# A graph layer with experts on one core: quads placed by a plan that counts GpSimd's splits, projections that ask for fewer edge sums, queries of group two in group one, and the experts' last bias in one pass

**Profile.** How to read it: one execution, slowest core, us unless ns; L and a number is a source line. 1 busy time by engine, 2 the same in 40 slices (tenths; PEclk the granted TensorE clock), 3 DMA queues, 4 the chain that set the end, 5 groups by cost and what they waited for, 6 DMA issues and landing times.

```text
span 925.3 us, 14209 instructions
## 1 busy us (share of the span) xinstructions
PE 808.1 (87%) x4677; PEld 618.9 (67%) x4677; DVE 522.6 (56%) x1740; ACT 384.2 (42%) x882; POOL 437.1 (47%) x453
## 2 busy tenths in 40 slices
PE   2597797999999999788578999989999999898996
PEld 1254454675766657556456677778888888888896
DVE  6554354355464555536746764755755855657644
ACT  1343243334333423222043544455555455455563
POOL 3487777577777777787887777500000000000000
PEclk9999897999999999899779999999999999999999
DMA  8723753233333334425223334200001001000000
GB/s 191 234 85 91 255 154 105 78 105 103 104 103 107 103 106 122 126 72 183 88 84 106 102 103 146 77 1 23 18 1 40 1 1 39 1 19 1 2 16 17
DMA packets 41059, 76.69 MB, mean 83 GB/s; under 512 B 8279, under 2 KB 26359, under 8 KB 40988
## 3 DMA queue, kind: packets, MB, share of 16 engines
q0 software_dynamic: 18816, 51.41, 19.2%
q1 hardware_dynamic: 21824, 23.77, 8.8%
q10 hardware_dynamic: 348, 0.60, 0.3%
HBM read 66.15 MB, written 9.60 MB: 82 GB/s over the span
## 4 chain that ended last, share of the span: by engine, by line
PE 56%; POOL 16%; DVE 14%; issue 7%; DMA 4%; ACT 2%; SPq 1%; ACTq 0%; DVEq 0%; POOLq 0%
POOL msg L650 12%; PE ps_row L720 12%; PE ps_big L720 11%; PE ps_big L816 7%; PE ps_agg L728 4%; PE ps_agg L833 4%; PE ps_row L823 4%; DVE h_hl L1344 3%; POOL ew_hl L667 2%; PE ps_big L772 2%; PE ps_row L797 2%; PE ps_tr L850 2%; DMA msg<-xn_rows,srcT 2%; PE ps_agg L720 2%; PE ps_att L850 1%
## 5 line engine op out<-in xcount | busy, mean ns | idle before, releaser
L650 POOL DMA_INDIRECT msg<-xn_rows,srcT x392 | 386.2, 985 | 133.3 <-issue 114.9
L1344 DVE TENSOR_TENSOR h_hl<-h_whole,h_hl 128x500 fp32r<-128x500 f32 (+1 forms) x168 | 100.5, 621 | 76.6 <-ACT h_whole L1027 57.0
L720 PE MATMUL ps_row<-ew_hl,h_hl 128*125 128x256 f32 x900 | 122.8, 290 | 14.2 <-DVE h_hl L1344 14.1
L720 PEld LDWEIGHTS ps_row<-ew_hl,h_hl 128*125 128x125 f32 x900 | 113.9, 188 | 26.2 <-issue 22.5
L1026 ACT ACTIVATE h_hl<-ps_big,eb_sb 128x500 fp32r<-128x500 f32 (+1 forms) x146 | 93.7, 642 | 86.2 <-PE ps_big L720 80.6
L720 PE MATMUL ps_big<-h_hl,ew_hl 128*128 128x500 f32 (+1 forms) x504 | 112.1, 371 | 3.5 <-DVE h_hl L1344 3.5
L720 PEld LDWEIGHTS ps_big<-h_hl,ew_hl 128*128 128x128 f32 x504 | 89.6, 188 | 15.3 <-issue 5.6
L833 PE MATMUL ps_agg<-msg,onehot 128*32 128x256 f32 x784 | 64.1, 399 | 33.4 <-DMA msg<-xn_rows,srcT 33.1
L1027 ACT ACTIVATE h_whole<-ps_big,eb_sb 128x500 f32<-128x500 f32 (+1 forms) x146 | 92.8, 635 | 0.0
L720 PE MATMUL ps_big<-x_hl,ew_hl 128*128 128x500 f32 (+1 forms) x372 | 90.4, 392 | 0.3
L1352 DVE SCALAR_TENSOR_TENSOR resid<-ps_row,gates_all,resid 125x256 f32<-125x256 f32 x150 | 72.3, 482 | 28.7 <-PE ps_row L720 25.1
(11 more groups left out here) (230 smaller groups left out, 1138.3 us busy)
## 6 DMA issues: line engine op xcount, KB each, us to landing
msg<-xn_rows,srcT POOLq DMA_INDIRECT x392
ew_raw<-in_ew SPq DMA_DIRECT2D x18, 256.0 KB, 4.2
xn_columns<-xnT SPq DMA_DIRECT2D x5, 625.0 KB, 11.0
resid<-in_x SPq DMA_DIRECT2D x5, 560.0 KB
out_rows<-resid SPq DMA_DIRECT2D x4, 500.0 KB
xn_rows<-xn_rows SPq DMA_DIRECT2D x3, 560.0 KB
xn_slab<-xn_columns SPq DMA_DIRECT2D x3, 500.0 KB, 4.2
xn_slab<-xn_columns SPq DMA_DIRECT2D x3, 375.0 KB, 3.6
```

Source lines behind the costliest of these rows:

```text
L650: nc.gpsimd.indirect_dma_start(out=msg[:, place, :], out_offset=None, in_=xn_dram[:, :], in_offset=bass.IndirectOffsetOnAxis(ap=srcT[:, q ...
L720: last = nc.tensor.matmul(out, w, x, start=(k == 0), stop=(k == len(steps) - 1))
L1344: nc.vector.tensor_tensor(out=hl[:, 1, m, 0:w], in0=whole[:, 1, m, 0:w], in1=hl[:, 0, m, 0:w].bitcast(F32), op=ALU.subtract).then_inc(lo, 1)
```

**Old kernel.**

- median of 3 runs: 928.89 us
- the profiled execution, its own time: 927.5 us
- its span: 925.3 us
- PE busy: 808.1 us (87%)
- VectorE (DVE) busy: 522.6 us (56%)
- ScalarE (ACT) busy: 384.2 us (42%)
- GpSimd (POOL) busy: 437.1 us (47%)
- mean granted TensorE clock: 0.968

**Computes.**

```python
xn = layernorm(x)
# graph part
nb  = segment_sum(edge_w[:, None] * xn[src], dst, 3125)
o   = xn @ w_self.T + nb @ w_neigh.T
gnn = o / max(norm(o), 1e-12)
# linear attention and its MLP
Q, K, v = elu(xn @ Wq) + 1, elu(xn @ Wk) + 1, xn @ Wv / N
msg = attention_by_sums(Q, K, v) @ Wm          # sums over all nodes, 8 heads of 32
msg = layernorm(msg, g1, b1)
mix = xn + layernorm(relu(concat(xn, msg) @ W1) @ W2, g2, b2)
x = x + gnn + mix
# experts
f = layernorm(x)
p = softmax(relu(f @ rw1 + rb1) @ rw2 + rb2)
w, i = top_k(p, 2);  w = softmax(w)
y = relu(relu(f @ ew1 + eb1) @ ew2 + eb2) @ ew3 + eb3   # for each expert
return x + sum over the two chosen experts of w * y
```

**Modification.** The plan of the quads adds 2.35 us to a quad's landing for each split that GpSimd has done behind the quads before it; as the place of the splits hangs on the order, the order is made twice. A projection J of slab s waits for the window sums of the quads that reach its last node plus 3 (before: for all quads ahead of it in the list, and at least 5 more than reach it). The four query steps of group two move from the second round to behind the first group's statistics (S). The last bias of the experts is held in 18 rows (high part, low part, high part), the gates in 18 matching columns (high, high, low), so that one fp32r matmul replaces an fp32 one over 128 padded rows; VectorE makes the parts, and the padding and its memsets go.

```diff
-        yield from of("* Q2 Q3 * A0 A1 ... T4 M3 M4 * S * * N0 N1 N2 N3 N4", 0, None)
+        yield from of("* Q2 Q3 * A0 A1 ... T4 M3 M4 * S", 0, None)
+        yield from of("Q0 * Q1 Q2 * Q3", 1, None)
+        yield from of("* N0 N1 N2 N3 N4", 0, None)
         for g in range(NG - 1):
-            yield from of("H0 Q0 H1 Q1 * Q2 H2 Q3 H3 * A0 A1 T0 H4 ...", g + 1, g)
+            yield from of("H0 H1 * H2 H3 *" if g == 0 else "H0 Q0 H1 Q1 * Q2 H2 Q3 H3 *", g + 1, g)
+            yield from of("A0 A1 T0 H4 ...", g + 1, g)
...
-        return NQ if s == NS - 1 else min(NQ, -(-last * E // (N * QE)) + 5)
+        return NQ if s == NS - 1 else min(NQ, -(-last * E // (N * QE)) + 3)
...
+        def landed():
+            done = 0
+            for k in range(q):
+                done += sum(1 for _ in range(2) if done < 3 * NX and k >= split_after[done // 3])
+            return 43.0 + 5.05 * (q + 1) + 4.5 + 2.35 * done
+
         def due(slack):
-            return q < NQ and t >= 43.0 + 5.05 * (q + 1) + 4.5 + slack
+            return q < NQ and t >= landed() + slack
...
-                while q < quads_needed(step[1]):
+                while q < min(quads_needed(step[1]) + 1, NQ):
+                    t = max(t, landed()) + COST["G"]
                     yield ("G", q)
-                    q, t = q + 1, max(t, 43.0 + 5.05 * (q + 1) + 4.5) + COST["G"]
+                    q += 1
...
-    ORDER = tuple(with_quads())
+    first_order = tuple(with_quads((NQ,) * NX))
+    ORDER = tuple(with_quads([quads_before(step, first_order) + 1 for step in FREED_BY]))
+    SPLIT_AFTER = [quads_before(step, ORDER) + 1 for step in FREED_BY]
...
-    ADDED = [NQ if s == NS - 1 else max(quads_before(("J", s, 0)) - 1, 0) for s in range(NS)]
+    ADDED = [quads_needed(s) for s in range(NS)]
...
-        b3_sb = sb("b3_sb", [128, D])
+        b3_raw = sb("b3_raw", [3 * NX, D])
+        b3_hl = sb("b3_hl", [3 * NX, D], F32R)
+        b3_low = sb("b3_low", [128, 2])
...
-        gate_pad = sb("gate_pad", [ER, ST, 128])
-        gates_col = sb("gates_col", [128, SW])
+        gate_hi = sb("gate_hi", [TR, ST, NX], F32R)
+        gate_pad = sb("gate_pad", [ER, ST * 3 * NX])
+        gates_col = sb("gates_col", [3 * NX, SW], F32R)
...
-                        last = nc.tensor.transpose(bank[:, t * TR:(t + 1) * TR], gate_pad[0:TR, t, :], ident[0:TR, 0:TR])
+                        last = nc.tensor.transpose(bank[0:3 * NX, t * TR:(t + 1) * TR], gate_pad[0:TR, t * 3 * NX:(t + 1) * 3 * NX],
+                                                   ident[0:TR, 0:TR])
...
-                    nc.tensor.matmul(bank[0:TR, 0:D], gates_col[:, t * TR:(t + 1) * TR], b3_sb[:, :], start=True, stop=True
+                    pe.wait_ge(s_b3, 1)
+                    nc.tensor.matmul(bank[0:TR, 0:D], gates_col[:, t * TR:(t + 1) * TR], b3_hl[:, :], start=True, stop=True
...
+                        ln.link(nc.vector.tensor_copy(b3_hl[:, :], b3_raw[:, :]))
...
+                        ln.link(nc.vector.tensor_tensor(out=gate_hi[:, 0:n, :], in0=o1, in1=o2, op=ALU.add))
...
+                        nc.vector.tensor_copy(pad[:, :, 0, :], hi)
+                        nc.vector.tensor_copy(pad[:, :, 1, :], hi)
+                        ln.link(nc.vector.tensor_tensor(out=pad[:, :, 2, :], in0=gates_all[:, t0:t0 + n, :], in1=hi,
+                                                        op=ALU.subtract))
```

More of the change, by code:

```diff
@@ L166, in of @@
                     yield from slab_step(token, 0)
-        yield from of("* Q2 Q3 * A0 A1 T0 A2 T1 M0 * A3 T2 M1 A4 T3 M2 * T4 M3 M4 * S * * N0 N1 N2 N3 N4", 0, None)
+        yield from of("* Q2 Q3 * A0 A1 T0 A2 T1 M0 * A3 T2 M1 A4 T3 M2 * T4 M3 M4 * S", 0, None)
+        yield from of("Q0 * Q1 Q2 * Q3", 1, None)
+        yield from of("* N0 N1 N2 N3 N4", 0, None)
         for g in range(NG - 1):
-            yield from of("H0 Q0 H1 Q1 * Q2 H2 Q3 H3 * A0 A1 T0 H4 A2 T1 M0 * A3 T2 M1 H5 A4 T3 M2 * T4 M3 H6 M4 * S H7 "
+            yield from of("H0 H1 * H2 H3 *" if g == 0 else "H0 Q0 H1 Q1 * Q2 H2 Q3 H3 *", g + 1, g)
+            yield from of("A0 A1 T0 H4 A2 T1 M0 * A3 T2 M1 H5 A4 T3 M2 * T4 M3 H6 M4 * S H7 "
                           "P0 * P1 * N0 P2 N1 P3 * N2 P4 N3 N4 R", g + 1, g)
@@ L218, in quads_needed, with with_quads @@
         last = (SLABS[s][0] + SLABS[s][1]) * TR
-        return NQ if s == NS - 1 else min(NQ, -(-last * E // (N * QE)) + 5)
-    def with_quads():
+        return NQ if s == NS - 1 else min(NQ, -(-last * E // (N * QE)) + 3)
+    def with_quads(split_after):
         t, q = 34.0, 0
+        def landed():
[3 more added lines that the diff above has]
+            return 43.0 + 5.05 * (q + 1) + 4.5 + 2.35 * done
         def due(slack):
-            return q < NQ and t >= 43.0 + 5.05 * (q + 1) + 4.5 + slack
+            return q < NQ and t >= landed() + slack
         for step in planned():
@@ L243, in with_quads, with quads_before @@
             t += cost(step)
-    ORDER = tuple(with_quads())
+    def quads_before(step, order):
+        return sum(1 for other in order[:order.index(step)] if other[0] == "G")
+    FREED_BY = (("T", NG - 1, TG - 1), ("N", NG - 1, TG - 1), ("H", NG - 1, 2 * H1 - 1), ("H", NG - 1, 2 * H1 - 1),
+                ("H", NG - 1, 2 * H1 - 1), ("R", NG - 1, 0))
+    first_order = tuple(with_quads((NQ,) * NX))
+    ORDER = tuple(with_quads([quads_before(step, first_order) + 1 for step in FREED_BY]))
+    SPLIT_AFTER = [quads_before(step, ORDER) + 1 for step in FREED_BY]
     NTH, COUNT = {}, {}
@@ L284, in gps_layer_kernel @@
         held[bank] = step
-    def quads_before(step):
-        return sum(1 for other in ORDER[:ORDER.index(step)] if other[0] == "G")
-    ADDED = [NQ if s == NS - 1 else max(quads_before(("J", s, 0)) - 1, 0) for s in range(NS)]
+    ADDED = [quads_needed(s) for s in range(NS)]
+    assert all(ADDED[s] < quads_before(("J", s, 0), ORDER) for s in range(NS - 1))
     REACHED = tuple((lo, hi, (SLABS[s][0] + SLABS[s][1]) * TR if s >= 0 else 0)
                     for s, lo, hi in zip(range(-1, NS), [0] + ADDED, ADDED + [NQ]) if hi > lo)
-    FREED_BY = (("T", NG - 1, TG - 1), ("N", NG - 1, TG - 1), ("H", NG - 1, 2 * H1 - 1), ("H", NG - 1, 2 * H1 - 1),
-                ("H", NG - 1, 2 * H1 - 1), ("R", NG - 1, 0))
-    SPLIT_AFTER = [quads_before(step) + 1 for step in FREED_BY]
     assert max(SPLIT_AFTER) + NX < NQ
@@ L432, in gps_layer_kernel @@
         reach = at("reach", [1, NQ], AFTER + 5120 + 1600 + 512)
-        win_iota_i = gate_pad[:, 0, 0:WIN].bitcast(I32)
+        win_iota_i = gate_pad[:, 0:WIN].bitcast(I32)
         ps_agg = pb("ps_agg", [128, 2, 512])
@@ L461, in gps_layer_kernel @@
                                                            sem("s_placed"), sem("s_add"))
-        s_z, s_bd = sem("s_z"), sem("s_bd")
+        s_z, s_bd, s_b3 = sem("s_z"), sem("s_bd"), sem("s_b3")
         s_el, s_norm1, s_h2done = sem("s_el"), sem("s_norm1"), sem("s_h2done")
@@ L552, in _ @@
             sp.dma_start(rw1_raw[:, 1, :, :], chunked(rw1)).then_inc(s_rw1, 16)
-            sp.wait_ge(s_ident, 3)
             for t, w in ((ws_sb[:, :, :], chunked(w_self_t)), (wn_sb[:, :, :], chunked(w_neigh_t)),
-                         (rb1_sb[:, :], rb1c), (rw2_sb[:, :], rw2), (b3_sb[0:NX, :], eb3),
+                         (rb1_sb[:, :], rb1c), (rw2_sb[:, :], rw2), *((b3_raw[k * NX:(k + 1) * NX, :], eb3) for k in range(3)),
                          (eb_sb[:, 0, :, :], eb1c), (eb_sb[:, 1, :, :], eb2c)):
@@ L614, in _ @@
             nc.gpsimd.iota(place_i[:, :], pattern=[[1, 1]], base=0, channel_multiplier=1).then_inc(s_place, 1)
-            nc.gpsimd.memset(b3_sb[:, :], 0.0).then_inc(s_ident, 1)
             for e in range(NX):
@@ L842, in _ @@
                     n = tile_of(s, t)
-                    pe.wait_ge(s_wffn, 16 * 7)
+                    pe.wait_ge(s_wffn, 16 * 9)
                     pe.wait_ge(s_add, ADDED[s])
@@ L1020, in _ @@
                     n = SLABS[s][1] * TR
-                    nc.scalar.copy(gates_col[:, 0:n], bank[:, 0:n]).then_inc(s_ev["g"], 1)
+                    nc.scalar.copy(gates_col[:, 0:n], bank[0:3 * NX, 0:n]).then_inc(s_ev["g"], 1)
                 elif kind == "E":
@@ L1086, in _ @@
             dve.sem_inc(s_spill, 1)
-            p.add(nc.vector.memset(gate_pad[:, :, :], 0.0))
             p.add(nc.vector.memset(zr[:, :, :], 0.0))
@@ L1196, in _ @@
                                                    in1=b2_bc[:, :].unsqueeze(1).broadcast_to([TR, TG, D]), op=ALU.add))
+                    if g == NG - 1:
+                        dve.wait_ge(s_wffn, 16 * 9)
+                        ln.add(nc.vector.tensor_scalar(b3_low[:, 0:1], place_f[:, :], float(NX), None, ALU.is_ge))
+                        ln.add(nc.vector.tensor_scalar(b3_low[:, 1:2], place_f[:, :], float(2 * NX), None, ALU.is_lt))
+                        ln.link(nc.vector.tensor_copy(b3_hl[:, :], b3_raw[:, :]))
```

(18 more changed lines are left out.)

**Effect.** The kernel now needs 3.0% less time.

The changed kernel takes 899.07 us (median, 898.96 to 902.38) against 928.06 us for the kernel before on the same chips: a ratio of 0.9696, with a 95% interval of 0.9663 to 0.9728, so 29 us less.

What follows compares the result with a forecast made beforehand. The prediction took TensorE to bound the kernel, 808 of 925 us busy and nearly gapless after 520 us. Its terms summed 10 + 5 + 2 + 3 + 8 - 4 = 24 us, giving 905 us, 892 to 920 in 8 of 10 cases.

Steps and rivals of the forecast that it cites:

- sign: Whole kernel: faster with chance 0.89, same 0.06, slower 0.05.
- the place of the gain: TensorE: wins in the gaps before 520 us, and by taking TensorE work away later.
- The plan: Quads placed before their messages land stop TensorE for 33.1 us; counting the weight splits gets about 10 us back.
- The second limit, VectorE's chain: In 450 to 470 us VectorE, busy 9.3 and 9.0 of 10 us, is the next limit (last layer norm, router).
- The looser wait of the projections: Second slab's projection waits 6.5 us for a window sum it doesn't need; about 5 us come back.
- The clock: With fewer gaps the granted clock, 0.67 and 0.50 in the 450 to 470 us windows, stays higher: 2 us.
- The queries of group two in the first group: They fill TensorE's 4.8 us wait for the first layer norm; their exponentials delay ScalarE's next evictions: 3 us gained.
- The bias: 25 products take 13.2 us as 50 instructions, 3.4 us as 25; with loads 8 us saved, all in the dense part.
- The costs: Displaced quads, three more VectorE operations a slab and the bias preparation cost 4 us.
- The way to a slower kernel: Late quads hold the four-message ring, GpSimd stops, splits come late, first slab's experts wait: about 935 us; slower 0.05.

**Why the prediction was right, and where its terms were off.**

The prediction said 905 us, 892 to 920; the kernel takes 899.1 us against 928.1 us. Time, sign and the place of the gain (the gaps ahead of 520 us) were right. The main cause is the plan of the quads. A quad is one step of TensorE with the messages of 4 x 128 edges, which GpSimd gathers; the plan now counts the expert weights that GpSimd splits in between, and so places fewer quads ahead of the router steps of the first two slabs (a slab is 4 or 3 of the 25 tiles of nodes; the attention takes them in 5 groups of 5). With the splits struck from the plan, and all else as changed, the kernel takes 923.5 us, 24.5 us more; the plan put alone into the kernel before takes 18.8 us off. With the changed order kept and only the splits on GpSimd moved back to their old places it takes 901.3 us, which the spread of the runs doesn't set apart from 899.1 us, so it is the place of the quads on TensorE that counts.

- **The plan, "about 10 of the 33.1 us back": the right cause at about half its size.** The step that failed was to price the plan by TensorE's waits for messages, 33.1 us. They fell by only 7.4 us, to 25.7. In the stretch from the fifth group's norms to the second slab's router product they are about the same with the plan and without it (12.2 and 13.0 us), and yet the stretch is 32.9 us shorter with it (134.43 against 167.28 us). A quad that stands early also spends its own work, 1.3 us at full clock (11 quads in 14.4 us), ahead of the steps that VectorE's chain needs; 14.9 of the 32.9 us are such work. The granted clock is lower there (0.86 against 0.94 over the stretch), and the same other steps are busy 9.3 us longer; 8.7 us are idle time of all kinds. That quads taken later cost time later was foreseen: the following stretch, with ten more of them, got 14.5 us longer, 1.5 us a quad against 3.7 us.
- **The second limit, VectorE's chain, was right.** The prediction held back most of the 33.1 us, as VectorE is itself busy in 450 to 470 us. That hole, with 9.55 of 10 us of VectorE busy, is still there and has only moved to 420 us. When the splits were moved back, the waits for messages fell to 8.7 us in all, and TensorE stood 8.9 us in one piece for VectorE instead.
- **The looser wait of the projections, 5 us: about right.** With the old wait for the sums of all placed quads put back the kernel takes 906.1 us, 7.0 us more; 3.0 us of it are the wait, and the projections behind it take up to twice their time (2.04 against 1.03 us) at a clock of 0.50.
- **The clock, 2 us for fewer gaps: too small.** It was counted for two windows of 10 us. In the stretch around them the same steps are busy 9.3 us less with the plan than without it; these are part of the 32.9 us above.
- **The queries of group two in the first group, 3 us: somewhat too small.** Put back, the kernel takes 905.2 us, 6.1 us more, of which the traces put 2.1 us ahead of the moved steps; the stretch that holds them takes 78.4 us instead of 73.8 us, so the move is worth about 4.6 us. TensorE's wait of 4.8 us for the first layer norm went, as foreseen. What the queries' exponentials cost on ScalarE, which the prediction set against it, no run shows by itself.
- **The bias, 8 us, "all in the dense part": wrong.** The step that failed was that TensorE bounds the dense part, read from its being nearly gapless. The row of the bias products fell by 6.6 us, from 13.2 to 6.6, and yet with the old fp32 bias put back the kernel takes 900.8 us, 1.8 us more and not clear of the runs' spread. From the third slab's gates to the last one's, the stretch takes 231.27 us with the old bias and 231.26 us with the new one; TensorE is 94% busy there. The kernels before and after agree as well: from the third slab's gates to the end they take 276.7 and 276.6 us. In the stretch between the gates the bias row falls by 3.6 us, TensorE's busy time by only 1.3 us, as the rest lay over other products, and the wait for VectorE's low parts grew from 5.9 to 7.1 us. VectorE's own added steps may have part in that; no run tells. The Trainium skill, Perfetto Trace Analysis, "Identifying the Most-Contended Engine", says that TensorE's busy share is no good measure of how close a kernel is to roofline, because pipelined instructions look smaller in the trace. The trace agrees so far that 1.3 us of busy time less (218.14 to 216.86) changed nothing.
- **The costs, 4 us, set against the gains for displaced quads and VectorE's added work.** The displaced quads cost far more than that, 14.5 us, but they belong to the plan's term; the bias preparation is seven VectorE instructions at 121 us, of 0.15 to 0.47 us.
- **The way to a slower kernel** (late quads hold the ring of messages, GpSimd stops, the splits come late and the first experts wait for them) came about only in its first half. GpSimd did wait longer for TensorE to free the ring, 15.2 us against 8.2, and its last gather starts at 600.5 instead of 592.8 us; but its last split starts at 458.5 instead of 478.1 us, and no wait of TensorE ends with a split.

So the total was near partly by luck: an underestimate of the plan, the clock and the queries and an overestimate of the bias met. The parts also don't add up: the other three are worth 10.8 us together once the plan is in, and 5.1 us without it. The traces show how a lead is lost at a quad that hasn't landed: the kernel without the plan is 4.2 us ahead of the kernel before at the first slab's gates (479.3 against 483.5 us), waits 2.7 us for messages at the next quad where the kernel before waits 0.3 us, goes on at the lower clock (0.50 from 485 to 495 us), and both reach the second slab's router product at 542.0 us. That this alone explains the difference of 5.7 us is argued and wasn't tried.

**What to carry to other kernels.**

Where engines take steps in one fixed order, as here, place a step that waits for a slow producer by when its data will land, with all of the producer's other work counted. Its price at an early place is more than its wait: here it was also its own work ahead of a chain on another engine, and slower steps behind it at a lower clock (0.86 against 0.94). Test the price by the length of the same stretch of steps in two profiles, not by the row of waits; and before an engine is made faster, look for the wait that stands behind the shortened step: here it took the 1.3 us that the shorter bias product left.

**What the runs showed of the hardware.**

VectorE's steps with two inputs in SBUF took up to twice their time in the hole while GpSimd split weights. In the changed kernel the five first steps of the last group's norm ran while GpSimd issued gathers, the five second ones beside one more gather and then the splits; with the splits moved it was the other way round. VectorE's timeline (start, us) of the changed kernel:

```profile
424.78 2.07 DVE L1272 SCALAR_TENSOR_TENSOR rowC<-rowC,mv_g,g_bc 125x256 f32<-125x256 f32 x5
426.88 3.78 DVE L1278 SCALAR_TENSOR_TENSOR resid<-rowC,rs_g,resid 125x256 f32<-125x256 f32 x5
```

The kernel with the splits moved:

```profile
423.34 4.31 DVE L1272 SCALAR_TENSOR_TENSOR rowC<-rowC,mv_g,g_bc 125x256 f32<-125x256 f32 x5
427.69 2.07 DVE L1278 SCALAR_TENSOR_TENSOR resid<-rowC,rs_g,resid 125x256 f32<-125x256 f32 x5
```

GpSimd's timeline of the changed kernel:

```profile
427.18 1.01 POOL L664 DMA_INDIRECT msg<-xn_rows,srcT  x1 [0.30 <-issue]
428.20 0.78 POOL L679 CAST ew_hl<-ew_raw 128x512 fp32r<-128x512 f32 x1
429.06 1.32 POOL L681 TENSOR_TENSOR ew_hl<-ew_raw,ew_hl 128x512 fp32r<-128x512 f32 x1
```

GpSimd's timeline with the splits moved:

```profile
423.16 1.27 POOL L681 TENSOR_TENSOR ew_hl<-ew_raw,ew_hl 128x512 fp32r<-128x512 f32 x1
424.38 0.80 POOL L679 CAST ew_hl<-ew_raw 128x512 fp32r<-128x512 f32 x1
425.26 1.32 POOL L681 TENSOR_TENSOR ew_hl<-ew_raw,ew_hl 128x512 fp32r<-128x512 f32 x1
426.73 0.98 POOL L664 DMA_INDIRECT msg<-xn_rows,srcT  x1 [0.15 <-issue]
```

Five such VectorE steps take 2.07 us beside gathers and 3.78 or 4.31 us beside splits. The Trainium skill, SBUF — State Buffer, "Who interferes with whom", says that a VectorE instruction with two inputs in SBUF contends with a GpSimd instruction that reads SBUF; these steps are of that kind, and the trace agrees. So the splits cost time twice, on GpSimd and, 1.7 to 2.2 us here, in the chain of VectorE in the same hole. What the kernel would gain without this no run shows.
